# Row stores on ScalarE's queue, later loads of layer 1's first weight pieces, and chunk 0 loaded by two queues

## The diff under test

ScalarE's queue now stores the rows of chunks 1 to 7: chunk 1 ahead of all units, chunk 2 ahead of the rounding of unit 1, and chunk c + 2 ahead of the rounding of chunk c's first unit. SyncE's queue stores chunk 0 and loads the pairs of all chunks; chunk 0's first part of partners is loaded by ScalarE's queue. Layer 1's pieces 0 and 1 are loaded by SyncE's queue behind the pairs of chunks 3 and 5, and split two chunks later, behind the first unit of chunks 5 and 7.

```diff
--- before.py
+++ after.py
@@ -140,13 +140,19 @@
 
 
 EARLY_PIECES = 2
+LOADED_BEHIND = {3: 0, 5: 1}
+assert len(LOADED_BEHIND) == EARLY_PIECES
+
+
+STORED_AHEAD = {FIRST_UNIT[PASS_OF[0, c]]: c + 2 for c in range(1, CHUNKS - 2)}
+STORED_AHEAD[END_UNIT[0] - 1] = 2
 
 
 LO_FIRST = (END_UNIT[0] - 1,)
 
 
 SPLIT_BEHIND = {FIRST_UNIT[PASS_OF[1, 0]] - 1 + n: FIRST_PIECE[1] + n for n in range(EARLY_PIECES, LAYER_PIECES)}
-SPLIT_BEHIND |= {1 + n: FIRST_PIECE[1] + n for n in range(EARLY_PIECES)}
+SPLIT_BEHIND |= {FIRST_UNIT[PASS_OF[0, c + 2]]: FIRST_PIECE[1] + n for c, n in LOADED_BEHIND.items()}
 W2_PASSES = [PASS_OF[1, CHUNKS - LAYER_PIECES + n] for n in range(LAYER_PIECES)]
 SPLIT_BEHIND |= {FIRST_UNIT[p] + 2: FIRST_PIECE[2] + n for n, p in enumerate(W2_PASSES)}
 
@@ -280,16 +286,22 @@
             engine.dma_start(mirror[0:PAIR_ROWS, first:first + count], w0_mirror[:, first:first + count]
                              ).then_inc(mirror_loaded[n], 16)
 
-        def load_pairs(engine, c):
-            slot, p = c % PAIR_SLOTS, PASS_OF[0, c]
+        def wait_rows(engine, c):
             if c >= PAIR_SLOTS:
 
                 engine.wait_ge(products_made, END_UNIT[PASS_OF[0, c - PAIR_SLOTS]])
             engine.wait_ge(x_stored[c], 16 * (2 if c else GATHERS))
+
+        def load_own(engine, c):
+            slot = c % PAIR_SLOTS
             engine.dma_start(x_own[slot][0:PAIR_ROWS],
                          x_rows[c, 0:FIELDS, :].unsqueeze(1).to_broadcast([FIELDS, TURNS, CHUNK])
                          ).then_inc(pairs_loaded[slot][0], 16)
-            for part, (start, count) in enumerate(units_of(p)):
+
+        def load_partners(engine, c, parts):
+            slot, p = c % PAIR_SLOTS, PASS_OF[0, c]
+            for part in parts:
+                start, count = units_of(p)[part]
 
                 first = x_rows[c, start:start + count, :]
                 partners = bass.AP(tensor=first.tensor, offset=first.offset,
@@ -297,6 +309,21 @@
                 engine.dma_start(pairs[slot][0:PAIR_ROWS, start:start + count].rearrange("p i s -> p (i s)"), partners
                              ).then_inc(pairs_loaded[slot][part], 16)
 
+        def load_pairs(engine, c):
+            wait_rows(engine, c)
+            load_own(engine, c)
+            load_partners(engine, c, range(len(units_of(PASS_OF[0, c]))))
+
+        def store_rows(engine, c, first, count, row):
+            rows = x_rows[c, row:row + count * GATHER_FIELDS, :].rearrange("f (b d) -> (f b) d", d=DIM)
+            engine.dma_start(rows.rearrange("(q r) d -> r q d", r=GATHER),
+                             gathered[0:GATHER, c, first:first + count]).then_inc(x_stored[c], 16)
+
+        def store_x(engine, c):
+            engine.wait_ge(gathered_chunk[c], 16 * GATHERS)
+            store_rows(engine, c, 0, GATHERS, 0)
+            store_rows(engine, c, 0, REPEATED_GATHERS, FIELDS)
+
         def turned(p):
             return mix[p % BANK_SLOTS][0:HIDDEN, :, 0:CHUNK]
 
@@ -310,30 +337,18 @@
 
         @block.sync
         def _(sp):
-            def store_x(c):
-
-
-                def store(first, count, row):
-                    rows = x_rows[c, row:row + count * GATHER_FIELDS, :].rearrange("f (b d) -> (f b) d", d=DIM)
-                    sp.dma_start(rows.rearrange("(q r) d -> r q d", r=GATHER),
-                                 gathered[0:GATHER, c, first:first + count]).then_inc(x_stored[c], 16)
-
-                if c > 0:
-                    sp.wait_ge(gathered_chunk[c], 16 * GATHERS)
-                    store(0, GATHERS, 0)
-                    store(0, REPEATED_GATHERS, FIELDS)
-                    return
+            def store_first():
                 for q in range(GATHERS):
                     sp.wait_ge(gathered_first[q], 16)
                     if q < REPEATED_GATHERS:
 
-                        first = x_rows[c, q * GATHER_FIELDS, :]
+                        first = x_rows[0, q * GATHER_FIELDS, :]
                         rows = bass.AP(tensor=first.tensor, offset=first.offset,
                                        ap=[[DIM, GATHER], [FIELDS * CHUNK, 2], [1, DIM]])
-                        sp.dma_start(rows, gathered[0:GATHER, c, q:q + 1].to_broadcast([GATHER, 2, DIM])
-                                     ).then_inc(x_stored[c], 16)
+                        sp.dma_start(rows, gathered[0:GATHER, 0, q:q + 1].to_broadcast([GATHER, 2, DIM])
+                                     ).then_inc(x_stored[0], 16)
                     else:
-                        store(q, 1, q * GATHER_FIELDS)
+                        store_rows(sp, 0, q, 1, q * GATHER_FIELDS)
 
             def load_hidden(g, grid, part):
                 p, slot = GRID_PASSES[g], g % GRID_SLOTS
@@ -375,14 +390,14 @@
 
             sp.dma_start(all_ids[0:GATHER], ids).then_inc(ids_loaded, 16)
             load_mirror(sp, W0_PIECES - 1)
-            store_x(0)
-            store_x(1)
-            load_pairs(sp, 1)
-            store_x(2)
-            for c in range(2, CHUNKS):
-                if c + 1 < CHUNKS:
-                    store_x(c + 1)
+            store_first()
+            wait_rows(sp, 0)
+            load_own(sp, 0)
+            load_partners(sp, 0, [1])
+            for c in range(1, CHUNKS):
                 load_pairs(sp, c)
+                if c in LOADED_BEHIND:
+                    load_raw(sp, FIRST_PIECE[1] + LOADED_BEHIND[c])
             load_fields(0, 0, 0, UNIT, 0)
             wait_stored(0)
             load_hidden(0, 0, 0)
@@ -512,13 +527,14 @@
                     load_mirror(act, n)
             for tile, source in [(ident[:], identity), (bias[0:HIDDEN], biases), (top1_bias[:], b_top1)]:
                 act.dma_start(tile, source).then_inc(small_loaded, 16)
-            load_raw(act, FIRST_PIECE[1])
             for n in range(W0_PIECES):
                 split_hi(n)
-            load_pairs(act, 0)
-            for n in range(1, EARLY_PIECES):
-                load_raw(act, FIRST_PIECE[1] + n)
+            wait_rows(act, 0)
+            load_partners(act, 0, [0])
+            store_x(act, 1)
             for k in range(len(UNITS)):
+                if k in STORED_AHEAD:
+                    store_x(act, STORED_AHEAD[k])
                 make_hi(k)
                 p, n = UNITS[k][0], k - FIRST_UNIT[UNITS[k][0]]
                 if PASSES[p][0] == 1 and n in (1, 2):
@@ -626,7 +642,6 @@
             for k in range(len(UNITS)):
                 if k in LO_FIRST:
                     make_lo(k)
-                    split_lo(SPLIT_BEHIND[k])
                 if k + 1 < len(UNITS):
                     make_products(k + 1)
                 if k not in LO_FIRST:
```

## What the kernel has to compute

```python
for i in range(3):
    z = jnp.einsum('bmd,bnd->bmnd', x, hidden).reshape(B, -1, D)
    cur = jax.nn.relu(jnp.einsum('bcd,co->bod', z, Ws[i]) + bs[i][None, :, None])   # 200 outputs
    if i != 2:
        hidden, direct = cur[:, :100, :], cur[:, 100:, :]
    else:
        direct = hidden = cur
    finals.append(direct)
z = jnp.sum(jnp.concatenate(finals, axis=1), axis=-1)
h = jnp.concatenate([z, dense_ctx], axis=1)
h = relu(h @ W_top1 + b_top1); h = relu(h @ W_top2 + b_top2); y = h @ W_top3
```

## The kernel as it stood

| what | before |
| --- | --- |
| time, median of 3 runs | 389.56 us (389.08 to 389.99) |
| the profiled execution: its time, span of its slowest core | 388.98 us, 387.2 us |
| TensorE matmul busy | 349.5 us (90%) |
| VectorE busy | 340.4 us (88%) |
| ScalarE busy | 231.8 us (60%) |
| GpSimd busy | 30.2 us (8%) |
| chain that ended last, by engine | PE 74%, DMA 8%, POOL 7%, DVE 6% |
| mean granted TensorE clock, slowest core | 0.991 |

### Its profile

One profiled execution on the slowest core, in us unless ns is written; L12 is line 12 of the kernel. 1 busy time (PEld: TensorE's weight loads), 2 busy tenths in 40 slices (PEclk: granted clock), 3 DMA queues, 4 the chain that ended last, 5 costly groups with the idle time before them and its releaser, 6 DMA issues.

```text
span 387.2 us, 6026 instructions; the slowest of 8 cores (382.1 to 387.2 us)
## 1 busy us (share of the span) xinstructions
PE 349.5 (90%) x2363; PEld 344.8 (89%) x2363; DVE 340.4 (88%) x226; ACT 231.8 (60%) x638; POOL 30.2 (8%) x29
## 2 busy tenths in 40 slices
PE   0055697998999999999999999999999999999997
PEld 0055697897999999999999999999999999999997
DVE  1265888999999999999999999999999999999942
ACT  1133455593858495858585847566666676666732
POOL 4788200000000000000000000000000000000000
PEclk9999699999999999999999999999999999999999
DMA  6485879998649765867766464989282837460000
GB/s 188 92 240 124 241 234 255 266 250 234 174 132 222 194 178 161 207 170 188 179 167 185 109 193 101 247 212 227 84 216 80 207 109 176 119 165 2 0 2 0
DMA packets 24022, 63.21 MB, mean 163 GB/s; under 512 B 7337, under 2 KB 12877, under 8 KB 23891
## 3 DMA queue, kind: packets, MB, share of 16 engines
q1 hardware_dynamic: 20001, 57.49, 57.1%
q10 hardware_dynamic: 3226, 5.03, 4.4%
q0 software_dynamic: 768, 0.32, 0.8%
HBM read 60.66 MB, written 2.17 MB: 162 GB/s over the span
## 4 chain that ended last, share of the span: by engine, by line
PE 74%; DMA 8%; POOL 7%; DVE 6%; issue 3%; SPq 1%; POOLq 1%; ACT 0%; ACTq 0%
PE mix L681 71%; POOL gathered L430 7%; DMA hidden<-hidden_rows 4%; DVE z_lo L613 3%; DMA gathered<-table,table_rows 2%; DVE z L607 2%; PE mix L696 2%; DMA x_rows<-gathered 1%; DVE w_split L574 1%; DMA all_ids<-ids 1%; POOLq L164 1%; PE mix L703 0%; PE mix L737 0%; DVE copied L619 0%; PE top_mix L703 0%
## 5 line engine op out<-in xcount | busy, mean ns | idle before, releaser
L681 PE MATMUL mix<-w_split,z_hi 126*128 126x400 f32 (+2 forms) x1104 | 222.2, 350 | 24.8 <-ACT z_hi L452 24.8
L681 PEld LDWEIGHTS mix<-w_split,z_hi 126*128 126x128 f32 (+2 forms) x1104 | 198.2, 191 | 25.0 <-issue 24.0
L452 ACT ACTIVATE z_hi<-z 126x1792 fp32r<-126x1792 f32 (+5 forms) x91 | 136.8, 1503 | 97.3 <-DVE z L607 97.2
L613 DVE TENSOR_TENSOR z_lo<-z,z_hi 126x1792 fp32r<-126x1792 f32 (+5 forms) x91 | 160.8, 1768 | 0.2 <-ACT z_hi L452 0.2
L681 PEld LDWEIGHTS mix<-w_split,z_lo 126*128 126x128 f32 (+2 forms) x1104 | 137.2, 193 | 14.7 <-DVE z_lo L613 14.5
L607 DVE TENSOR_TENSOR z<-fields,hidden 126x1792 f32<-126x1792 f32 (+3 forms) x81 | 144.5, 1783 | 6.6 <-PE mix L681 5.2
L681 PE MATMUL mix<-w_split,z_lo 126*128 126x200 f32 (+2 forms) x1104 | 139.2, 276 | 10.8 <-DVE z_lo L613 10.7
L503 ACT ACTIVATE mix<-mix,bias 100x32 f32<-100x32 f32 x176 | 45.0, 258 | 0.0
L503 ACT ACTIVATION_READ_ACCUMULATOR mix<-mix,bias 100x1 f32 x176 | 36.3, 206 | 0.0
L459 ACT ACTIVATE copied<-mix 128x400 f32<-128x400 f32 x24 | 12.1, 505 | 40.4 <-PE mix L681 28.6
L607 DVE TENSOR_TENSOR z<-pairs,x_own 117x1792 f32<-117x1792 f32 (+2 forms) x10 | 16.5, 1652 | 18.1 <-DMA pairs<-x_rows 18.1
(11 more groups left out here) (25 smaller groups left out, 23.3 us busy)
## 6 DMA issues: line engine op xcount, KB each, us to landing
fields<-x_rows SPq DMA_DIRECT2D x16, 882.0 KB
fields<-x_rows SPq DMA_DIRECT2D x16, 756.0 KB
fields<-x_rows SPq DMA_DIRECT2D x16, 640.0 KB, 12.7
pairs<-x_rows SPq DMA_DIRECT2D x6, 819.0 KB
hidden<-hidden_rows SPq DMA_DIRECT2D x16, 252.0 KB
w_raw<-w SPq DMA_DIRECT2D x3, 700.0 KB, 14.3
hidden<-hidden_rows SPq DMA_DIRECT2D x16, 128.0 KB, 11.1
w_raw<-w SPq DMA_DIRECT2D x3, 600.0 KB, 13.2
```

The lines of the kernel that those rows point to most:

```text
L452: act.activation(z_hi[k % Z_SLOTS][area(k)], z[k % Z_SLOTS][area(k)], ACT.Copy).then_inc(hi_made, 1)
L613: dve.tensor_tensor(z_lo[k % Z_SLOTS][area(k)], z[k % Z_SLOTS][area(k)], z_hi[k % Z_SLOTS][area(k)].bitcast(F32), ALU.subtract).then_inc(l ...
L681: mm = pe.matmul(place[:, b, 0:len(halves) * MIX], part[k % Z_SLOTS][rows, i, P * b:P * (b + 1)], w[layer][rows, halves[0]:halves[-1] + 1, ...
```

## A guess before measuring

The prediction took VectorE's first layer-1 multiply, 69.25 us before, as the bound. Traffic gave 5 us sooner, including about 3 us for extra weights; against it the 1.40 us split, net about 3.7 us: 385.9 us, from 383.0 to 388.6 us.

## Measured

New time over old: 1.0292, so slower.

The changed kernel takes 400.85 us (median of 6 runs, 400.51 to 403.35), the kernel before 389.77 us in the same series. The ratio is 1.0292, 95% interval 1.0264 to 1.0320: slower by 11 us. The forecast was 385.9 us. Runs in which the cores of one die show a lower granted clock are left out of every ratio and median from here on.

A forecast was written before the change was run, and what follows sets the result against it.

The forecast's parts named there:

- What bounds the kernel: Before layer 1: what counts is when VectorE can multiply layer 1's first unit, 69.25 us before; the later chain is left alone.
- The late split of weight piece 1: At layer 1's start: VectorE's split of piece 1, 1.40 us, formerly in slack, falls behind the first layer-1 product, on the chain.
- On ScalarE's queue chunk 2's rows should go out near 23 us and land near 25, so its loads start about 5 us sooner: Early chunks: chunk 2's loads, issued only at 30.66 us before, start about 5 us sooner.
- That store can land about 3 us sooner: End of the gathers: the store following the last gather, which lands at 47.5 us, can land about 3 us sooner.
- The strongest counter-case: Before layer 1: in-order ScalarE's gather waits stall VectorE and TensorE; layer 1 at 69 us or later, end near 391 us; slower: 0.09.
- The sum by traffic: Chunk 0 to layer 1: 0.94 MB per chunk each 4.5 to 5 us puts layer 1 at about 64 us, 5 us sooner.
- The hole of 30 to 40 us: From 30 to 40 us before the change: DMA engines run at 0.58, against 0.95 from 54 to 69 us.
- The extra weights in the crowded stretch: Before layer 1: 0.7 MB of weights that used to load in an idle stretch, about 3 us, included in the traffic sum.

## Review

### Why the prediction was wrong

The main cause, as measured: the row stores of chunks 4 to 7 were moved from SyncE's queue to ScalarE's. With these four put back alone, and all else left as changed, the kernel took 394.29 us and not 400.85 us, so this is 6.6 us of the loss of 11.1 us. Two things come together in it. The first is that the stores go out later: on one core chunk 6's rows at 49.55 us, where they went out at 41.27 us before, because ScalarE issues them in program order behind a copy that waits for TensorE, which in turn waits for earlier chunks' loads. The second is that on a queue of its own a store moves beside the loads and not ahead of them, so that both end together and SyncE, which waits for the rows, has no loads left under way. With the stores moved up in ScalarE's order, chunk 7's from 54 to 43 us and sooner than before the change, the kernel still took 398.81 us, and the rows of chunk 5, stored at 35.93 us, let their loads go only at 45.10 us, just as the DMA engines ran empty. SyncE's waits for landed rows rose from 9.3 to 29.5 us (mean of the cores).

How the 6.6 us divide between the two is less sure. Moving the stores up in ScalarE's order gave 2.0 us by the medians, and the intervals of the ratios overlap (1.0167 to 1.0279, 1.0264 to 1.0320). That the rest is the second point is inferred from the holes in the DMA traffic: the mean DMA share from 40 to 54 us is 0.62 in the changed kernel, 0.72 with the stores moved up and 0.87 with the four stores on SyncE's queue. It is not that a store lands faster on SyncE's queue: with all stores there the rows of chunk 5 took 9.5 us from the end of their store's issue to the issue of their loads, and 8.2 us with the stores moved up on ScalarE's queue (same core).

The Trainium skill's page "DMA: Bandwidth & Descriptors", section "Issuing engines are not separate DMA queues", says that DMAs started by different engines run on the same 16 DMA engines and interleave, and that starting them from several engines saves only the issue time. The trace agrees as far as it goes: the second queue brought no earlier landing of the late stores. The same page of the Trainium skill, section "Queues, rings and completion order", says that a DMA's completion write lands only after every earlier write of that DMA engine, of other queues too. That would make a store's completion wait for loads; rows that land just as the engines run empty agree with it. But in the changed kernel the store's packets themselves were late: on one core ScalarE's queue moved 197 packets in the 7 us from 38 to 45 us, and 459 small ones in the 1.5 us after, when the loads were nearly through. That is enough to explain the landing there, and no run here shows how much the completion write adds.

Point by point:

- What bounds the kernel: right. The end follows the first layer-1 product. On all cores the time from it to the end was 318.0 us before and 319.3 us after, within 0.1 us.
- The late split of weight piece 1 goes onto the chain, 1.40 us: right, 1.3 us measured.
- "On ScalarE's queue chunk 2's rows should go out near 23 us and land near 25, so its loads start about 5 us sooner": right, and better than said. On core 4 chunk 2's loads were issued at 22.45 us, 8 us sooner than before (30.58 us). It bought nothing that can be told from the noise: with the other stores on SyncE's queue, chunks 1 to 3 stored by ScalarE or by SyncE gave 394.29 and 394.91 us.
- "That store can land about 3 us sooner", of the last chunk's rows: this is the step that failed. The rows were stored at 54.26 us on one core and not at 44.80 us. The prediction priced the store by its gather alone, at 47.5 us, and took ScalarE to be free to issue it then. The strongest counter-case named just this (ScalarE runs in order) but priced it at 391 us, since it let ScalarE wait for gathers, not for its own copies, and foresaw no late landing.
- The sum by traffic, "without the hole a chunk's 0.94 MB follows each 4.5 to 5 us" and layer 1 at 64 us: wrong. It assumes a queue that never runs empty. The hole of 30 to 40 us did close in part (mean DMA share 0.65 before, 0.78 after), but wider ones opened: from 40 to 54 us the mean share fell from 0.79 to 0.62. Layer 1 started at 71.1 to 79.9 us.
- The extra weights in the crowded stretch, "at about 3 us": perhaps mis-sized, by a little. With stores on SyncE's queue, late weights cost 2.8 us together with the split (394.91 and 392.12 us), so about 1.5 us for the traffic, which the intervals do not separate from nothing or from 3 us. With the stores on ScalarE's queue, putting the weights back gained 0.5 us, less than can be told from nothing. That a queue which waits for rows has room for weights would explain it, but is not shown, as the early weights also held up chunk 1 there.
- Chunk 0 by two queues had no term in the prediction. Alone it is slower, 392.12 us (ratio 1.0070, 1.0031 to 1.0109), as chunk 1's rows were then stored behind chunk 0's loads and its own loads went out at 26.99 us, not at 17.71 us.

Put back one after the other, the parts are: all stores on SyncE's queue again 5.9 us (400.85 to 394.91 us), then the weights early again 2.8 us (to 392.12 us), then chunk 0's loads 2.2 us (to 389.92 us, the kernel before in that series). In another order they are not the same: with the stores left on ScalarE's queue the weights alone gave 0.5 us.

### What to carry to other kernels

A store in a chain of gather, store and load should be issued where nothing but its gather holds it, and ahead of loads that can go on while it lands. Moved to a compute engine's queue, it inherits that engine's waits, and these can hang on the very loads that the store releases. Before a hole in the DMA traffic is counted as gain, ask what will be queued behind the wait that closes it; the share of the DMA engines after the change is the figure to forecast, not the bytes alone.

### What the runs showed of the hardware that was not expected

- How late a small store lands, on core 4 of the changed kernel, from the end of its last issue to the issue of the load that waits for it: chunk 0's last part (13 KB, DMA share 0.25) 1.1 us, from 10.51 to 11.59 us; chunk 1's rows (65 KB, behind chunk 0's loads) 3.3 us, from 16.25 to 19.55 us; chunk 5's rows (65 KB, loads' queue full) 7.9 us, from 38.90 to 46.79 us, though it went over a queue of its own. SyncE's queue brings no sure gain: there chunk 7's rows took 6.4 us in the kernel before (45.84 to 52.25 us), and chunk 5's rows 9.5 us with all stores put back on it (35.21 to 44.67 us).
- A store of 65 KB in small packets on ScalarE's queue, beside loads on SyncE's, hardly advances while the loads move: 197 packets of its queue in 7 us (38 to 45 us), then 459 in 1.5 us.
- A stall that is not explained: on core 1 of the changed kernel ScalarE's first copy waited 11.39 us, until 39.48 us, though TensorE had ended that chunk by 27.2 us; VectorE waited there too, 8.83 us until 35.82 us. The profile puts it down to another core or an unknown queue. It makes core 1 the slowest of the changed kernel, but it isn't the main cause: the other seven cores' spans rose by 5.6 to 11.1 us too.
